# Local attention: the output product behind the next query projection, its addition behind the division

## The diff under test

On TensorE the output product of a pair leaves the end of the slot in which its second unit is turned and goes into the next slot, behind that slot's query projection and ahead of the first transposes. On VectorE its addition goes from the head of that next slot to behind the division (`normal`), ahead of the rotations. The loop of TensorE gets one more slot for the last product. The work is the same; `wide_attention` is the same in both kernels.

```diff
-        for s in range(N + OL):
+        for s in range(N + OL + 1):
...
                 project(s, 0, Q, "q")
+            if s > OL and (s - OL) % 2 == 0:
+                pe.wait_ge(sem("v"), min(s, N))
+                if s - OL >= 4:
+                    pe.wait_ge(sem("added"), (s - OL) // 2 - 1)
+                project_out((s - OL) // 2 - 1)
             if old:
                 turn_probs(s - XL, 0)
...
             if done:
                 turn_out(s - OL)
-                if (s - OL) % 2 == 1:
-                    pe.wait_ge(sem("v"), min(s + 1, N))
-                    if s - OL >= 2:
-                        pe.wait_ge(sem("added"), (s - OL) // 2)
-                    project_out((s - OL) // 2)
...
         for s in range(N + OL + 1):
-            if s > OL and (s - OL - 1) % 2 == 1:
-                add((s - OL - 1) // 2)
             if 0 <= s - OL < N:
                 inverse(s - OL)
...
             if 0 <= s - OL < N:
                 normal(s - OL)
+            if s > OL and (s - OL) % 2 == 0:
+                add((s - OL) // 2 - 1)
             if s < N:
                 rotate(s, 0, 0)
```

## The computation

```python
def attn_layer(x, Wqkv, qs, ksc, Wo):
    qkv = x @ Wqkv
    q, k, v = jnp.split(qkv, 3, -1)
    # ... heads of 64
    q = l2norm(q) * qs
    k = l2norm(k) * ksc
    q = q * cos * scale + rotate_half(q) * sin * scale
    k = k * cos * inv + rotate_half(k) * sin * inv
    out = local_attention(q, k, v)   # softmax over this window and the one before
    out = out.transpose(0, 2, 1, 3).reshape(b, n, INNER)
    return out @ Wo

for i in range(DEPTH):
    x = attn_layer(shift_tokens(x), Wqkv[i], q_scale[i], k_scale[i], Wo[i]) + x
    x = ffn_layer(shift_tokens(x), ln_g[i], ln_b[i], W1[i], b1[i], W2[i], b2[i]) + x
```

## Where the time went without the edit

| | |
|---|---|
| time, median of 3 | 4214.98 us (4212.55 to 4218.53) |
| profiled execution | 4210.26 us, span 4208.5 us |
| PE busy | 3593.0 us, 85% |
| DVE busy | 2300.1 us, 55% |
| ACT busy | 1781.1 us, 42% |
| POOL busy | 1517.1 us, 36% |
| mean granted TensorE clock | 0.918 |

### Its profile

One profiled execution on the slowest core, in us unless ns is written; L12 is line 12 of the kernel. 1 busy time (PEld: TensorE's weight loads), 2 busy tenths in 40 slices (PEclk: granted clock), 3 DMA queues, 4 the chain that ended last, 5 costly groups with the idle time before them and its releaser, 6 DMA issues. The chain is left out here.

```text
span 4208.5 us, 101798 instructions
## 1 busy us (share of the span) xinstructions
PE 3593.0 (85%) x41208; PEld 2158.3 (51%) x41208; DVE 2300.1 (55%) x3832; ACT 1781.1 (42%) x3420; POOL 1517.1 (36%) x2566
## 2 busy tenths in 40 slices
PE   6998767888899798789878888878888988999989
PEld 3444554535466455455545535544553554555634
DVE  4334446556455566466466556647645664465533
ACT  2222233434333455355455445535544553355412
POOL 0000004436000477087267527717744770133300
PEclk7998778989989899899999989999988998799989
DMA  1110001010000111111111011111111110577511
GB/s 57 47 57 22 0 0 34 16 29 20 12 1 1 46 29 29 34 32 29 32 32 31 22 41 30 29 33 32 29 39 25 29 29 22 169 230 230 173 69 65
DMA packets 114592, 198.81 MB, mean 47 GB/s; under 512 B 20081, under 2 KB 77745, under 8 KB 110897
## 3 DMA queue, kind: packets, MB, share of 16 engines
q1 hardware_dynamic: 111184, 190.53, 15.1%
q10 hardware_dynamic: 2928, 1.61, 0.1%
HBM read 89.44 MB, written 51.51 MB: 33 GB/s over the span
## 5 line engine op out<-in xcount | busy, mean ns | idle before, releaser
L1075 PE MATMUL psum<-s_wqkv,s_hT 128*128 128x512 f32 x1344 | 714.8, 621 | 107.7 <-DVE s_hT L1365 87.0
L1318 POOL TENSOR_TENSOR s_cs<-s_cs,s_sn 128x512 f32<-128x512 f32 x448 | 568.8, 1272 | 366.0 <-DVE s_sn L1393 361.3
L1346 POOL TENSOR_TENSOR s_qn<-s_cs,s_rn 128x512 f32<-128x512 f32 x448 | 457.8, 1044 | 2.3 <-PE psum L1082 1.0
L1237 ACT ACTIVATE s_sq<-psum 128x512 f32<-128x512 f32 x448 | 267.4, 597 | 388.4 <-PE psum L1075 387.6
L1436 DVE TENSOR_TENSOR stream_y<-stream_y,psum 128x256 f32<-128x256 f32 x112 | 47.2, 421 | 624.7 <-PE psum L1153 624.7
L1153 PE MATMUL psum<-s_oT,s_wo 128*128 128x256 f32 x896 | 266.1, 449 | 87.2 <-ACT s_oT L1283 87.2
L1388 DVE TENSOR_TENSOR s_cs<-psum,s_tab 128x512 f32<-128x512 f32 x448 | 306.4, 684 | 58.7 <-issue 31.5
L1313 POOL MEMSET s_kT<- 128x256 f32 (+1 forms) x8 | 2.9, 365 | 886.0 <-POOLq L84 886.0
L1075 PEld LDWEIGHTS psum<-s_wqkv,s_hT 128*128 128x128 f32 x1344 | 224.0, 200 | 189.2 <-DVE s_hT L1365 94.0
L1393 DVE TENSOR_TENSOR s_sn<-psum,s_tab 128x512 f32<-128x512 f32 x448 | 305.1, 681 | 0.0
L1398 DVE TENSOR_REDUCE s_ss<-s_sq 128x8 f32<-128x512 f32 x448 | 303.0, 676 | 0.0
(11 more groups left out here) (340 smaller groups left out, 7406.6 us busy)
## 6 DMA issues: line engine op xcount, KB each, us to landing
rel_d<-s_raw SPq DMA_DIRECT2D x64, 768.0 KB, 4.0
s_vb<-s_va SPq DMA_DIRECT2D x576, 65.0 KB, 2.0
s_rel<-rel_d SPq DMA_DIRECT2D x64, 512.0 KB, 5.1
s_cb<-comb_d SPq DMA_DIRECT2D x18, 1024.0 KB, 5.6
s_wqkv<-in_l_wqkv SPq DMA_DIRECT2D x7, 1536.0 KB, 6.7
s_vb<-s_va SPq DMA_DIRECT2D x48, 130.0 KB, 2.3
s_vb<-s_va SPq DMA_DIRECT2D x192, 32.5 KB, 1.8
s_wo<-in_l_wo SPq DMA_DIRECT2D x7, 512.0 KB, 6.8
```

The source lines that it names most:

```text
L1075: pe.matmul(psum[:, bank, :], hT[:, b % 2, cols(t, P)], wqkv[:, cols(kind * G + g, BANK)], start=True, stop=True).then_inc(sem(name), 1)
L1237: act.activation(sq[:, kind, :], psum[:, (Q, K)[kind], :], ACT.Square).then_inc(sem(name), 1)
L1318: pool.tensor_tensor(cs[:, kind, u % 3, :], cs[:, kind, u % 3, :], sn[:, kind, u % 2, :], ALU.add).then_inc(sem(name), 1)
L1346: pool.tensor_tensor(qn[:, kind, u % 2, :].rearrange("p (h d) -> p h d", h=8), cs[:, kind, u % 3, :].rearrange("p (h d) -> p h d", h=8), o ...
```

## Timing with the edit

New time over old: 0.9712, so faster.

| | before | after |
|---|---|---|
| time, median | 4216.75 us (4 runs, 4212.55 to 4225.66) | 4096.74 us (4 runs, 4089.29 to 4102.04) |
| span of the profiled execution | 4208.5 us | 4099.2 us |
| PE busy | 3593.0 us | 3545.1 us |
| DVE busy | 2300.1 us | 2337.1 us |
| mean granted TensorE clock | 0.918 | 0.925 |

The ratio is 0.9712, 95% interval 0.9685 to 0.9738: 120 us faster. The forecast was 4132 us in 4100 to 4172.

What follows compares the result with a forecast made beforehand. TensorE was taken as the engine others wait for in local-attention layers; 0.70 to 0.78 us times 112 products gives 78 to 87 us, taken as 83, nothing for VectorE: 4132 us, 8 in 10 between 4100 and 4172.

Steps and rivals of the forecast that it cites:

- the sum: Whole kernel: 83 us saved on TensorE by hiding the product's wait, nothing more for VectorE, giving 4132 us.
- the hidden wait: TensorE, local-attention layers: query projection fills the output product's wait for ScalarE's copy, saving 78 to 87 us, taken as 83.
- the wrong count of products: Local-attention layers: the saving of 0.70 to 0.78 us was taken for all 112 output products.
- 1.44 + 1.96: TensorE, last transposes to next slot's first after an odd unit: 3.40 us instead of 4.10, so 0.70 us saved.
- the addition's move: VectorE: addition behind the division finds work instead of idling 3.96 us; adds slack, not speed, so no gain counted.
- The feared delay of rotations and value projection: VectorE: moved addition holds both back about 1 us in each of 112 slots, about 4240 us; slower had chance 0.04.

## Looking back

### Why the prediction was right in direction and too small

The cause of the 120 us (4216.75 to 4096.74 us) is TensorE's order. The output product used to wait for ScalarE's copy of the transposed output; now the next query projection fills that wait. With the product alone moved the kernel took 4107.7 us, with the addition alone moved 4211.98 us, each against 4214.2 us before. With the wait put back behind the projection (94 us in all) it took 4202.01 us.

The step that failed is the sum: TensorE's clock was put at nothing in it, without a reason, and it gave back about 31 us in the trace. The named gain itself, the hidden wait, was forecast at 83 us and was worth about 69. That the outcome came near the range is partly luck, since the wrong count of products hid part of the missing term.

- **The hidden wait: right, with two sizes off that partly cancel.** The prediction took 0.70 to 0.78 us for each of 112 products. The trace after gives 0.86 us (3.24 instead of 4.10 us from a slot's last transposes to the next slot's first). The step "1.44 + 1.96", the distance without a product plus the product, counted the product's displayed duration to the end of its last matmul; what it holds the engine up is 1.80 us, until the next transposes start. And 112 was the wrong count: only 80 products stand in a slot that has a projection. The other 32 still wait, 24.9 us of the former 87.2. 80 times 0.86 us is 69 us, below the 78 to 87 us that were forecast.
- **The clock: missing from the sum.** In the steady parts of the level 2 layers (from the eighth to the last query projection of each) TensorE stood at half clock for 82 us before and 10 us after. Of 104 products, 26 met half clock before and 8 after. The mean from a product's start to the next work fell in the steady parts from 2.26 to 1.82 us while the median stayed at 1.80: 0.43 us in 72 pairs, 31 us. This size rests on one profile each; in the one with only the addition moved, where TensorE's order is the old one, the mean was 2.13 us, which would make it 22 us. What the wait has to do with it was tested: with one matmul more ahead of each product the time from transposes to transposes stayed (4.03 us), the product was busy for 220.1 and 221.5 us instead of 266.1, and the kernel was faster for more work (ratios 0.9966 and 0.9947 in two measurements). Part of that comes from the added instruction, not from the filled wait: one of only 4 columns took the product to 243.6 us, and moved TensorE's idle times inside the scores, so that 18 products instead of 42 had one ahead. Of these 18, 8 met half clock with 4 columns, 2 and 3 with 512. Nor is it idle time as such: with 94 us of idle time put back behind the projection the half clock stayed away (17 us). The old wait stood right behind the scores, which have idle time of their own, and 24 of the 26 products at half clock had over 1 us of it ahead. That the two together make the clock fall is read from these counts, not shown by a run that takes the scores' idle time away.
- **A small term that was missed.** After the old product the unit's query transposes started 0.11 us later than they do now (1.05 instead of 0.94 us after the key projection), in 72 pairs 8 us. A likely reason is that ScalarE squares the query projection before it copies the transposed probabilities, and that the product now stands between the two. This was read, not tested.
- **The sum.** 69 + 31 + 8 is 108 us; the profiled spans differ by 109 us, and the medians by 120 us. The four runs of each kernel lie within 13 us, and 24 later runs of the kernel before within 33 us, so the last 11 us stay unassigned.
- **The rest.** That the addition's move gives nothing of its own was right on the old order of TensorE: moved alone it gave a ratio of 0.9998 (0.9976 to 1.0019), although VectorE's wait fell from 625 to 195 us. The feared delay of rotations and value projection, which was to give 4240 us, did not come.

The measured time lies 3 us below the range, less than the spread of the runs. The size was off because the sum was made of waits alone. The row read for it had a mean of 449 ns per product instruction, and the timeline elsewhere had the same product at 3.10 us instead of 1.96; neither was followed up.

### What to carry to other kernels

Work that waits for a copy can be issued behind the next independent work of the same engine. Count the gain only in the iterations that have such work; here the last four pairs of each layer had none. When idle time leaves TensorE, look at the granted clock and at the busy time of unchanged matmuls as well: part of the gain lies there. Compare the mean of a group with its median: 449 ns and 379 ns before, 405 and 379 after, told of the half clock without any look at clock records. And before an added instruction is taken as a test of one wait, check that the idle times elsewhere stayed where they were: here they did not.

### What the runs showed that was not expected

- One more matmul per product, even one of 4 columns, raised the idle time inside the 64-instruction score groups from 167 us to 229 to 242 us in three runs. The DMA records give a hint. The page has 335 packets on the queue q8, of kind instruction. In the kernel before, 48 idle times of over 1 us stand inside the scores, and 45 of them begin within 0.5 us of the end of such a packet, where about 8 would by chance. This points to the loading of TensorE's instructions, but no run tests it, and it stays open.
- Idle time of 1.18 us behind a 512-column projection, 80 times, left the clock at 1.00 for the most part (5 of 104 products met half clock); 0.78 us behind the scores had brought it down in 26 of 104, and in 24 of the 42 where the scores had over 1 us of idle time too.
- The half clock differs from execution to execution of nearly the same order: 82 us in the steady parts before, 54 us with the addition alone moved, at times that agree within 0.2%. A single profile does not settle a clock term.
